# Normalisation and logits inside the output projection, the last layer's weight folding inside the sorted feed-forward, weight loads without a wait at the end of their stage

**Trace summary.** The page is one execution under the profiler, slowest core; times in us unless marked ns, Lnnn a source line. Parts: engine busy times, 40 slices in busy tenths (PEclk is TensorE's granted clock), DMA queues, the critical chain, the costliest instruction groups (busy, mean ns, idle before and its releaser), DMA issues. The chain is left out here.

```text
span 2714.0 us, 33651 instructions
## 1 busy us (share of the span) xinstructions
PE 2402.6 (89%) x11268; PEld 1714.5 (63%) x11268; DVE 1588.1 (59%) x2546; ACT 974.1 (36%) x1433; POOL 812.8 (30%) x485
## 2 busy tenths in 40 slices
PE   7777679978999999599999999748889999994998
PEld 4677579864666665465566665548646666664997
DVE  4545344427777774477778777311277777734444
ACT  3222134423444443121344444201234444422443
POOL 0222023301444443045244444110014444420332
PEclk9555789967999999699899999969679999996999
DMA  1333133526434430312343442087154434301442
GB/s 35 105 95 121 59 108 114 153 80 173 101 86 104 103 78 16 110 52 95 88 109 84 100 103 60 13 290 241 54 156 100 105 88 100 86 8 47 118 120 84
DMA packets 109660, 267.39 MB, mean 99 GB/s; under 512 B 25907, under 2 KB 62813, under 8 KB 106434
## 3 DMA queue, kind: packets, MB, share of 16 engines
q1 hardware_dynamic: 108866, 264.00, 35.4%
q0 software_dynamic: 672, 1.84, 0.2%
HBM read 219.21 MB, written 46.41 MB: 98 GB/s over the span
## 5 line engine op out<-in xcount | busy, mean ns | idle before, releaser
L1110 DVE TENSOR_REDUCE keep_top<-banks 128x1 f32<-128x500 f32 x1008 | 656.0, 675 | 270.4 <-PE banks L1049 267.6
L1168 ACT ACTIVATE att_ex<-banks 125x896 f32<-125x896 f32 x576 | 526.1, 918 | 260.4 <-PE banks L1038 238.1
L1218 POOL TENSOR_TENSOR att_acc<-att_acc,att_two 125x896 f32<-125x896 f32 x186 | 393.2, 2114 | 448.1 <-DVE att_two L1125 434.2
L1066 PE MATMUL banks<-att_ex,att_v 125*64 125x448 f32 x2304 | 464.8, 545 | 0.0
L1049 PE MATMUL banks<-keep_kh,keep_qt 128*128 128x500 f32 x1008 | 392.7, 439 | 18.4 <-DVE keep_top L1110 7.2
L1125 DVE TENSOR_TENSOR att_two<-att_ex 125x896 f32<-125x896 f32 x288 | 315.2, 1133 | 49.7 <-ACT att_ex L1168 48.5
L1038 PE MATMUL banks<-keep_qt,keep_kh 128*125 128x448 f32 x1152 | 333.6, 371 | 2.3 <-ACT att_ex L1168 2.3
L1038 PE MATMUL banks<-att_qm,att_kl 65*125 65x448 f32 x1152 | 331.8, 369 | 0.0
L1066 PEld LDWEIGHTS banks<-att_ex,att_v 125*64 125x64 f32 x2304 | 152.5, 136 | 247.8 <-issue 200.7
L1447 PE MATMUL banks<-moe_xs,moe_w 128*128 128x448 f32 x1272 | 279.7, 370 | 23.9 <-DVE moe_xs L1562 22.9
L1049 PEld LDWEIGHTS banks<-keep_kh,keep_qt 128*128 128x128 f32 x1008 | 188.4, 198 | 175.2 <-issue 85.7
(11 more groups left out here) (227 smaller groups left out, 2435.0 us busy)
## 6 DMA issues: line engine op xcount, KB each, us to landing
keep_kh<-kvt_hi SPq DMA_DIRECT2D x96, 375.0 KB, 5.0
q_rows<-mats_q SPq DMA_DIRECT2D x24, 896.0 KB, 4.0
keep_qt<-q_rows SPq DMA_DIRECT2D x48, 448.0 KB, 6.4
moe_raw<-L_experts_dram SPq DMA_DIRECT2D x53, 384.0 KB, 4.1
att_kl<-kvt_lo SPq DMA_DIRECT2D x48, 375.0 KB, 8.1
att_v<-kvn SPq DMA_DIRECT2D x24, 720.0 KB
sort_wu<-L_experts_dram SPq DMA_DIRECT2D x14, 1024.0 KB, 7.1
moe_cb<-comb_rows SPq DMA_DIRECT2D x62, 224.0 KB
```

The lines of the kernel that those rows point to most:

```text
L1066: last = pe.matmul(PS[WEIGHED][64 * e:64 * e + 64, 0:HALF], v[:, s // 2, u, s % 2, :], ex[:, u % RING, e, :], start=u == 0, stop=u == UNIT ...
L1110: dve.tensor_reduce(top[:, s % 2, n // NS, n % NS:n % NS + 1], PS[6 + (PIECES * s + n) % 2][:, 0:SB], AX.X, ALU.max).then_inc(mx_done, 1)
L1168: act.activation(ex[:, u % RING], scored, ACT.Exp).then_inc(exp_done, 1)
L1218: pool.tensor_tensor(a, two[:, 0] if n == 1 else a, two[:, n % 3], ALU.add).then_inc(gathered, 1)
```

**Starting point.**

- time, median of 3: 2712.72 us (2711.11 to 2716.27)
- the profiled execution: 2715.86 us, span 2714.0 us
- PE busy: 2402.6 us (89%)
- DVE busy: 1588.1 us (59%)
- ACT busy: 974.1 us (36%)
- POOL busy: 812.8 us (30%)
- granted clock, mean: 0.883
- DMA, mean over the span: 99 GB/s

**Reference program.**

```python
def _L3_xattn_ref(hidden_q, kv_c, Wq, w_kc_q, w_kc_kv, W_qr, W_kr, Wo):
    q_hk = (hidden_q @ Wq.T).reshape(b, s, H, K)          # H 16 heads, K 128
    q_big = jnp.einsum('bshk,hkq->bshq', q_hk, w_kc_q)    # q 192
    kv_rope = kv_c * cos[None] + _rotate_half(kv_c) * sin[None]
    q_r = jnp.einsum('bshq,hqr->bhsr', q_big, W_qr)
    k_r = jnp.einsum('bld,hdr->bhlr', kv_rope, W_kr)
    attn = jax.nn.softmax(jnp.einsum('bhsr,bhlr->bhsl', q_r, k_r), axis=-1)
    ctx_c = jnp.einsum('bhsl,bld->bhsd', attn, kv_rope)
    ctx_lat = jnp.einsum('bhsd,hkd->bshk', ctx_c, w_kc_kv)
    return ctx_lat.reshape(b, s, H * K) @ Wo.T

def _L2_ffn_ref(hidden_states, router_w, gate_w, up_w, down_w):   # 8 experts, width 512
    route = jax.nn.sigmoid(x @ router_w)
    max_ind = jnp.argmax(route, axis=1)
    max_prob = jnp.take_along_axis(route, max_ind[:, None], axis=1)
    for e in range(num_experts):
        h = jax.nn.silu(x @ gate_w[e]) * (x @ up_w[e])
        out = out + jnp.where((max_ind == e)[:, None], h @ down_w[e], 0.0)
    return out * max_prob

x = x + jnp.tanh(g_xattn[3]) * _L3_xattn_ref(_layernorm(x), ctx_512, ...)
x = x + jnp.tanh(g_ffn[3]) * _L3_ffn_ref(_layernorm(x), ...)
```

**Modification.** The output projection also normalises each tile as soon as its x is there, turns it (PE, ACT) and, in layers 0, 2 and 3, forms its router logits, two tiles behind the projection; router weights and tables are loaded once, in the first stage. The waits of SyncE for the next attention's weights at the end of a stage become waits of PE on each weight where it is used. In the expert stage of layer 0 these weights are loaded in nine pieces, one with each chunk. In the sorted feed-forward, the folding of layer 3 is done: heads and keys before the first tile, with the third ring slot as scratch, queries and values after the last tile; the loads of wv, wo and wq are issued at tiles 2, 4 and 7. The separate folding stage of layer 3 falls away. Several buffers are laid over others that are free at the time.

```diff
 class FoldWeights:
+    def load_piece(self, sp, i):
+        n, a, z = self.pieces[i]
+        sp.dma_start(self.tiles[n][:, a:z, :], self.sources[n][:, a:z, :]).then_inc(self.arrived[n], 16)
-    def wait(self, sp, loaded):
-        sp.wait_ge(loaded, 16 * len(self.tiles))
+    def wait(self, pe, *names):
+        for n in names or self.tiles:
+            pe.wait_ge(self.arrived[n], self.expected[n])
...
+class Folding:
+    def heads(self, pe, g):
+        if g == 0:
+            self.W.wait(pe, "wqr", "wkr")
+        for h in range(4 * g, 4 * g + 4):
+            for c in range(2):
+                o = (c * 4 + h % 4) * D
+                last = pe.matmul(self.PS[self.four[g]][0:CQH, o:o + D], self.W["wqr"][:, h, CQH * c:CQH * c + CQH],
+                                 self.W["wkr"][:, h, :], start=True, stop=True)
+        last.then_inc(self.n_ready, 1)
...
+    def keys(self, pe, g):
+        if g == 0:
+            self.W.wait(pe, "wc")
+            pe.wait_ge(self.n_done, 4)
...
+    def values(self, pe, g):
+        if g == 0:
+            self.W.wait(pe, "wv", "wo")
...
+    def queries(self, pe, g):
+        if g == 0:
+            self.W.wait(pe, "wq")
+            pe.wait_ge(self.m_done, 2)
...
 def project_out(nc, G, l, Bm, ctxT):
             @block.tensor
             def _(pe):
+                def turn(t):
+                    pe.wait_ge(xn_ready, t + 1)
+                    for k in range(KC):
+                        last = pe.transpose(PS[t][:, 128 * k:128 * k + 128], xn[:, t, 128 * k:128 * k + 128], ident[:, :])
+                    last.then_inc(tr_done, 1)
+                def logits(t):
...
+                    pe.wait_ge(copied, t + 1)
+                    for k in range(KC):
+                        pe.matmul(PS[7][:, t * E:t * E + E], xT[:, k, 128 * t:128 * t + 128], wr[:, k, :],
+                                  start=k == 0, stop=k == KC - 1)
                 for t in range(NT):
                     for h in range(NP):
                         last = pe.matmul(PS[t][:, 0:H], ctxT[:, h, 128 * t:128 * t + 128], Bm[:, h, :],
                                          start=h == 0, stop=h == NP - 1)
                     last.then_inc(o_ready, 1)
+                    if t >= 2:
+                        turn(t - 2)
+                    if t >= 4:
+                        logits(t - 4)
+                turn(NT - 2)
+                for t in range(NT - 4, NT - 2):
+                    logits(t)
+                turn(NT - 1)
+                for t in range(NT - 2, NT):
+                    logits(t)
...
             @block.vector
             def _(dve):
+                c = Count(dve, chain)
                 for t in range(NT):
+                    one = slice(t, t + 1)
                     dve.wait_ge(o_ready, t + 1)
                     dve.scalar_tensor_tensor(x[:, t, :], PS[t][:, 0:H], G["tanh"][:, l:l + 1], x[:, t, :],
                                              ALU.mult, ALU.add).then_inc(x_done, 1)
+                    dve.wait_ge(x_done, t + 1)
+                    c.link(dve.bn_stats(stats[:, t, :], x[:, t, :]))
+                    c.link(dve.bn_aggr(mv[:, t, :], stats[:, t, :]))
+                    dve.tensor_scalar(ve[:, one], mv[:, t, 1:2], EPS, None, ALU.add).then_inc(var_ready, 1)
+                    dve.wait_ge(sqrt_done, t + 1)
+                    c.link(dve.reciprocal(r[:, one], sd[:, one]))
...
+                    dve.tensor_scalar(xn[:, t, :], x[:, t, :], mv[:, t, 0:1], r[:, one],
+                                      ALU.subtract, ALU.mult).then_inc(xn_ready, 1)
...
 def experts(nc, G, l, chunks, group_rows, groups_per_expert, W):
                     weights_of(c, s)
-                if W:
-                    W.load(sp, weights_in)
-                    W.wait(sp, weights_in)
+                    if W and 1 <= c <= len(W.pieces):
+                        W.load_piece(sp, c - 1)
...
 def sorted_experts(nc, G, W, A, Bm):
+        NEXT_WEIGHTS = {2: "wv", 4: "wo", 7: "wq"}
+        N = wu[0:CQH, RINGW - 1, :].rearrange("p (c h d) -> p c h d", c=2, h=NH)
+        fold = Folding(G, st, W, A, Bm, N, (*GATES, *UPS), YS)
...
-                for dst, src in ((wr[:, :, :], G["L2_router"]), (before[:, :], G["before"]), (tables[:, :], G["sorting"])):
-                    sp.dma_start(dst, src).then_inc(in_w, 16)
+                W.load_one(sp, "wqr")
+                W.load_one(sp, "wkr")
                 sp.wait_ge(zeroed, 1)
                 sp.dma_start(G["sorted_x"].rearrange("(n p) d -> p n d", p=128),
                              zeros.unsqueeze(1).broadcast_to([128, TILES, H])).then_inc(cleared, 16)
-                W.load(sp, weights_in)
+                W.load_one(sp, "wc")
...
-                for i in range(RINGW):
+                for i in range(RINGW - 1):
                     load_ups(i)
                     load_downs(i)
                 sp.wait_ge(scattered, 16 * NT)
                 for i in range(RINGX):
                     load_rows(i)
+                sp.wait_ge(fold.m_done, 2)
+                load_ups(RINGW - 1)
+                load_downs(RINGW - 1)
                 for i in range(TILES):
...
+                    if i in NEXT_WEIGHTS:
+                        W.load_one(sp, NEXT_WEIGHTS[i])
...
-                W.wait(sp, weights_in)
             @block.tensor
             def _(pe):
...
                 last.then_inc(counted, 1)
+                for g in range(4):
+                    fold.heads(pe, g)
+                for g in range(2):
+                    fold.keys(pe, g)
...
                 down(TILES - 1)
+                for g in range(4):
+                    fold.queries(pe, g)
+                pe.wait_ge(y_copied, TILES)
+                for g in range(4):
+                    fold.values(pe, g)
```

More of the change, by code:

```diff
@@ L263, in __init__, with load_one, load, normalise @@
         self.sources = {n: G[f"L{l}_{n}"] for n in shapes}
+        self.arrived = {n: G["weights_in"][n] for n in shapes}
+        cut = ("wc", "wq", "wo") if l else ()
+        self.pieces = [(n, a, z) for n, shape in shapes.items() for a, z in (
+            ((0, shape[1] // 2), (shape[1] // 2, shape[1])) if n in cut else ((0, shape[1]),))]
+        for n, _, _ in self.pieces:
+            G["weights_expected"][n] += 16
+        self.expected = dict(G["weights_expected"])
     def __getitem__(self, n):
         return self.tiles[n]
-    def load(self, sp, loaded):
-        for n, tile in self.tiles.items():
-            sp.dma_start(tile[:], self.sources[n]).then_inc(loaded, 16)
-    def wait(self, sp, loaded):
-        sp.wait_ge(loaded, 16 * len(self.tiles))
-def normalise(nc, G, name, W=None, rows=None):
+    def load_piece(self, sp, i):
+        n, a, z = self.pieces[i]
+        sp.dma_start(self.tiles[n][:, a:z, :], self.sources[n][:, a:z, :]).then_inc(self.arrived[n], 16)
+    def load_one(self, sp, name):
+        for i, piece in enumerate(self.pieces):
+            if piece[0] == name:
+                self.load_piece(sp, i)
+    def load(self, sp):
+        for i in range(len(self.pieces)):
+            self.load_piece(sp, i)
+    def wait(self, pe, *names):
+        for n in names or self.tiles:
+            pe.wait_ge(self.arrived[n], self.expected[n])
+def normalise(nc, G, name, W=None):
     x, xT, PS, ident = G["x"], G["xT"], G["PS"], G["ident"]
@@ L281, in normalise @@
         ve, sd, r, t = (st.sb(n, [128, NT]) for n in ("ve", "sd", "r", "t"))
-        xn = st.sb("xn", [128, NT, H]) if rows is None else rows
+        xn = G["xn"]
         chain, var_ready, sqrt_done, xn_ready, tr_done, copied = (
             st.sem(n) for n in ("chain", "var_ready", "sqrt_done", "xn_ready", "tr_done", "copied"))
-        weights_in = st.sem("weights_in")
         with nc.Block() as block:
@@ L291, in _ @@
                 if W:
-                    W.load(sp, weights_in)
-                    W.wait(sp, weights_in)
+                    W.load(sp)
+                    for dst, src in G["tables"]:
+                        sp.dma_start(dst, src).then_inc(G["tables_in"], 16)
             @block.vector
@@ L348, in _ @@
             def _(pe):
+                W.wait(pe)
                 for g in range(4):
@@ L1237, in project_out @@
 def project_out(nc, G, l, Bm, ctxT):
-    PS, x = G["PS"], G["x"]
+    PS, x, xT, xn, ident = G["PS"], G["x"], G["xT"], G["xn"], G["ident"]
+    routed = l != 1
+    wr = G[f"wr{l}"] if routed else None
+    E = wr.shape[2] if routed else 0
     with Stage(nc, f"out{l}") as st:
-        o_ready, x_done = st.sem("o_ready"), st.sem("x_done")
+        stats, mv = st.sb("stats", [128, NT, 6]), st.sb("mv", [128, NT, 2])
+        ve, sd, r, t2 = (st.sb(n, [128, NT]) for n in ("ve", "sd", "r", "t"))
+        o_ready, x_done, chain, var_ready, sqrt_done, xn_ready, tr_done, copied = (
+            st.sem(n) for n in ("o_ready", "x_done", "chain", "var_ready", "sqrt_done", "xn_ready", "tr_done", "copied"))
         with nc.Block() as block:
@@ L1253, in _ @@
             def _(pe):
```

(90 more changed lines are left out.)

58 lines of the change are left out of this document (46 added, 12 removed).

**Forecast.** Engines waiting in a chain bound the stage seams, DMA only the sorted feed-forward. 8.7 x 2 + 2.5 + 15 + 39.7 - 4 - 3 + 5.2 + 2 = 75 us less, so 2638 us, range 2618 to 2660.

**After the run.** New time over old: 0.9654, so faster.

The changed kernel takes 2621.84 us (2618.7 to 2624.04, 4 runs), against 2714.49 us (2711.11 to 2720.81, 4 runs) for the kernel before: 0.9654 of it, with a 95% interval of 0.9637 to 0.967. That is 92.7 us less, where 75 had been forecast; the time lies inside the forecast's range.

What follows compares the result with a forecast made beforehand.

Steps and rivals of the forecast that it cites:

- The folding stage falls away: Layer 3's separate folding stage, after the sorted feed-forward's normalisation, was to vanish: 39.7 us less.
- Overruns in the sorted stage: Queries and values overrun the 16.3 us of PE idle time by about 4; 4.5 MB more in the loop costs 3.
- The seams of layers 0 and 3: From first projection product to logits, PE nearly the only bound: 35.5 plus 0.7 us, about 8.7 us less each.
- layer 1: Seam of layer 1, which has no logits: some 2.5 of its 9.3 us were to go.
- The start of the sorted feed-forward: Stretch of 46.8 us before the first sorted tile to fall to about 34; with PE already warm, 15 us gained.
- less DMA ahead of the first tile: Of some 15 MB moved at the sorted stage's start, about 9 MB stay ahead; scatter and row loads then set about 34 us.
- the folding of keys hides there: Key folding before the first sorted tile was to hide in the start of about 34 us, at no cost.
- it leaves PE at the full clock: At the first sorted tile PE is already warm; granted clock was 0.50 before that tile, 0.96 after; part of the 15 us.
- No waits for weights at the ends of stages: Loads awaited at stage ends give 5.5 us less 0.3 after the experts, about 2 after the quantised layer.
- The forecast's way to a slower kernel: Extra weight loads and reused buffers stall the sorted loop, doubling its 82.6 us: about 2720 us; chance of slower 0.01.

Runs made afterwards that it cites:

- the kernel with the fusion undone: Changed kernel with normalisation again a stage after the output projection and logits heading the next stage, router weights and tables still preloaded, folding kept: 2650.49 us.

**Why the prediction was right, and which of its terms were not.**

The forecast was 2638 us, 75 less than before; measured were 2621.8, 92.7 less, near the lower end of the stated range of 2618 to 2660. The main cause of the gain is work moved into time in which PE had waited, in two places. The larger is the folding of layer 3: with it put back into its own stage the kernel took 2661.6 us, 39.7 more. The other is normalisation and logits: with these taken out of the projection again it took 2650.5 us, 28.7 more. With both undone it took 2683.8 us: the third part of the change, preloaded tables, later weight loads and no waits at stage ends, gives another 29.8 against 2713.6 for the kernel before. The three add to 98.2, 5.5 more than the whole; in the profiled executions they add to 96.9 against 94.6, within the spread of the runs. Of the some 20 us by which the forecast fell short in the profiled executions, 7 lie in the tiles and the gather, 9 in the seams (a seam is the stretch from the first projection product to the first work on the logits) and 2.5 in stretches that the change does not touch.

- The folding stage falls away, 39.7 us. Right: the time from the square root of the normalisation behind the sorted feed-forward to the queries of layer 3 fell from 45.5 to 5.7 us.
- Overruns in the sorted stage, put at 4 for queries and values and 3 for the DMA load in the tile loop. Wrong, and the largest miss of one term: tiles and gather, up to the square root of the next normalisation, took 100.5 us against 100.9 before, so nothing was paid. The forecast had priced the folding by its own stage, where 64 query products took 13.9 us and 32 value products 6.2 at a mean granted clock of 0.59. Right behind the tiles the clock was 1.00, full speed (2.4 GHz), and they took 7.25 and 3.73 us, inside the 16 us of the gather. Delayed until the gathered rows were back, the queries took 13.9 us again, at a clock of 0.50, and the kernel 19.2 us more. And the DMA engines, busy 0.73 of the loop before, took some 6 MB more, 4.5 of attention weights and 1.5 of the third expert (0.87, 335 instead of 247 GB/s), while the time from the first to the last tile's products did not grow (73.8 against 74.1 us).
- The seams of layers 0 and 3, forecast at 8.7 us each. Right in kind, wrong in size: they gave 11.1 and 12.9, and layer 1 gave 4.6 instead of 2.5. The sum took PE's 35.5 busy us over as they stood, but they held transposes and logits run at a low clock (0.62 over the last 19 us of the seam of layer 0). In the midst of the projection a logit product takes 0.13 us instead of 0.22, and the whole seam needs 32.3 us of PE in 33.8. With only the logits moved back behind the stage change, they ran at a clock of 0.50 and the kernel took 9.8 us more. The sum also used layer 0's numbers for layer 3, whose seam was longer (46.1 against 44.9 us; its logits waited 4.85 us for their weights and tables instead of 3.62). Not all of this is the fusion: with weights and tables preloaded but without the fusion, the four seams were already 15.4 us shorter than before.
- The start of the sorted feed-forward, forecast at 15 us, measured 15.9 with the seam ahead of it. From the stage's start to the turning of the first rows it was to fall from 46.8 to 34 us; it fell from 46.6 to 33.3. That this comes so close is in part luck: without the folding in it the same stretch took 29.4 us, so the gain by the loads was put 4.6 us too low, and the cost of the folding, put at nothing, hid that. The reason given, less DMA ahead of the first tile, holds: with all attention weights and a third expert loaded ahead again, in a kernel that folds layer 3 in its own stage, the first tile came 43.0 us after the router's exponential instead of 29.4, and the kernel took 15.1 us more. Two steps were wrong. One is that the folding of keys hides there: the first tile came after 33.3 us with it and after 29.4 without it, so it cost 3.9 us. The other is that it leaves PE at the full clock, worth the last 2 us: PE was busy for 28.4 of 33.2 us, but the granted clock stayed at 0.50, and the first tile's products took 6.27 us, hardly less than the 6.75 of before. The projection and normalisation ahead of the stage made up for it, 33.2 us instead of 35.8, where the forecast had counted nothing.
- No waits for weights at the ends of stages, forecast at 7.2 us. Right: 7.5 were measured (5.8 after the experts, 1.7 after the FP8 layer).
- The forecast's way to a slower kernel was that the added weight loads stall the loop over the sorted tiles. They did not: from the first to the last tile's products it was 73.8 us instead of 74.1.

The granted clock is what the forecast left out in two places (queries and values, logits) and counted wrongly in a third (the first sorted tile). The Trainium skill, "TensorE: Matmul & The Clock Gate", section "What's actually happening", says that the throttled state is the default and activity releases it. By that rule, products moved right behind dense ones can run at the full clock: the trace agrees, 7.25 against 13.9 us. Ahead of the first sorted tile the trace does not bear it out if activity is read as PE's busy time: 24.4 of 25.3 us busy with folding products, and the clock stayed at 0.50. On the start of the sorted stage the Trainium skill, "DMA: Bandwidth & Descriptors", section "Issuing engines are not separate DMA queues", says that DMAs issued by different engines run on the same 16 DMA engines and interleave. The trace agrees: with 6 MB more weights queued by SyncE, the expert loads among them took 23 us to land, while the scatters to DRAM that GpSimd issues in the same stretch landed after 8.1 us (medians; 6.3 without the 6 MB). The row loads, which SyncE issues behind these weights, had to wait: the first rows, 128 KB, came 17.9 us after their issue, and 2.0 us after it without the 6 MB.

**What to carry to other kernels.**

Price moved work by the clock it will run at, not by its row in the old profile: look up the granted clock of both places. Put small work directly behind the dense work of its engine, not after a pause: the same 64 products took 7.25 us there and 13.9 us after 13 us of idle time. And when the next stage's loads are queued before its first tile, ask which of them the first tile needs: moving 4.5 MB of weights and one expert behind the first rows brought that tile forward by 13.6 us. Look as well at what the first step of the chain waits for: with two weights queued ahead of the clearing, the scatter began 4 us later.

**What was unexpected of the hardware.**

- A busy PE at half clock. This window of the changed kernel holds the folding of heads and keys ahead of the first sorted tile:

```profile
1738.40:1763.70 25.30, 24.43 (x130) 24.23 (x130) 1.42 (x8) 2.97 (x6) 6.96 (x7) 0.50 0.87 297
```

  PE was busy for 24.4 of 25.3 us, and the granted clock was 0.50 (1.2 GHz) throughout; the 64 key products took 13.9 us here and 8.6 in the folding stage of the kernel before. There the value products came right before them, here the head products. The kernel before, with heads, values and keys one behind the other:

```profile
1914.20:1924.60 10.40, 10.39 (x64) 10.29 (x64) 0.00 (x0) 1.78 (x3) 0.00 (x0) 0.50 0.01 2
1924.60:1930.80 6.20, 6.20 (x34) 3.37 (x33) 2.07 (x3) 0.59 (x1) 0.00 (x0) 0.58 0.00 0
1930.80:1939.40 8.60, 8.60 (x68) 8.60 (x66) 0.69 (x1) 0.60 (x2) 0.00 (x0) 0.84 0.00 0
```

  Behind the values the clock rose, while PE had been busy throughout with the heads as well. No run exchanges the two groups, so that the values raise it is not shown.
- The same block of 28 logit products, behind a stage change and 0.73 us of idle time in each case, took 6.12 us in layer 0 and 3.94 in layer 3 of the kernel with the fusion undone:

```profile
320.58:326.70 6.12, 6.12 (x28) 6.01 (x28) 0.00 (x0) 1.24 (x1) 0.00 (x0) 0.50 0.01 1
2395.36:2399.30 3.94, 3.94 (x28) 3.83 (x28) 0.00 (x0) 1.25 (x1) 0.00 (x0) 0.80 0.00 0
```

  The granted clock was 0.50 in one and 0.80 in the other. Projection and transposes preceded them in both cases, and the runs do not settle why.
